# A pre-norm layer of windowed attention and a ternary feed-forward: probability times value four steps behind the scores, ternary transposes moved, prologue interleaved

## The diff under test

`LAG` goes from 3 to 4, so `attend` runs a step later, ScalarE copies `oo[0]` out in step 0 of the next phase, GpSimd's order follows, and one `attend` more stands behind the last phase. The four groups of ternary transposes stand behind output tile 2, and the first threshold step is one phase earlier. In the prologue VectorE's statistics of the second half run inside the first norm, the first head's scale steps inside the second, the reduction of the third weight load stands earlier, and TensorE's first two blocks are made by parts, both blocks in turn.

```diff
-        LAG = 3
+        LAG = 4
...
@@ GpSimd
             def phase(p, a, work):
+                if a == 1:
+                    globalnorm(p)
+                if not (p is 0 and a == 0):
+                    outputs(p - 1 + a, 1 - a, 0)
+                work()
                 if not (p is 0 and a == 0):
                     outputs(p - 1 + a, 1 - a, 1)
-                work()
-                if a == 0:
-                    globalnorm(p)
-                outputs(p, a, 0)
...
@@ ScalarE
-                    if s == 4 + LAG and follows:
-                        outcopy(p, a, 0)
+                    if s == 0 and not (p is 0 and a == 0):
+                        outcopy(p - 1 + a, 1 - a, 0)
                     if s == LAG and not (p is 0 and a == 0):
                         outcopy(p - 1 + a, 1 - a, 1)
...
             root(1, slice(0, ST // 2))
+            root(7, slice(ST // 2, ST))
+            act.wait_ge(s_z, 1)
+            nc.scalar.activation(sd[:, 0:1], ph[:, 0, 0, 0:1], ACT.Exp).then_inc(s_warm, 1)
             act.wait_ge(s_inv, 5)
...
-            ternarycopy(0)
             lasthigh(0)
-            ternarycopy(1)
             lasthigh(1)
-            ternarycopy(2)
-            ternarycopy(3)
+            for i in range(4):
+                ternarycopy(i)
...
@@ VectorE
+                    if p is LAST and a == 0 and s == 7:
+                        thresholds(0)
                     if not follows:
-                        if s == 0:
-                            thresholds(0)
...
-            firststats(0)
-            largest(0, 48)
-            dve.wait_ge(s_id, 2)
-            firstnorm(0, head0)
-            firstbroad(4, 0)
-            firstbroad(5, 0)
-            scorescale(0, 0)
+            def secondstats(i):
+                if i == 0:
+                    dve.wait_ge(s_x[1], 16)
+                stats(4 + i)
+
+            def firsthead(i):
+                if i == 0:
+                    largest(0, 48)
+                    normed(0)
+                    normed(1)
+                    dve.wait_ge(s_id, 2)
+                    firstbroad(0, 0)
+                    normed(2)
+                    firstbroad(1, 0)
+                    normed(3)
+                    firstbroad(2, 0)
+                elif i == 3:
+                    firstbroad(4, 0)
+                    firstbroad(5, 0)
+                    scorescale(0, 0)
+
+            dve.wait_ge(s_x[0], 16)
+            for t in range(4):
+                stats(t)
+            aggregate(range(4), 1, 4)
+            dve.wait_ge(s_ln2, 1)
+            rownorm(slice(0, 4), 1, 0, secondstats)
+            aggregate(range(4, 8), 2, 8)
+            dve.wait_ge(s_ln2, 2)
+            rownorm(slice(4, 8), 2, 6, firsthead)
             weightlo(0, MK)
             weightlo(1, MQ)
             xtlo(0, 0, 0)
             xtlo(1, 1, 0)
+            for t in range(4, 8):
+                normed(t)
             largest(1, 48)
-            firststats(1)
-            firstnorm(1, head1)
+            firstbroad(0, 1)
+            firstbroad(1, 1)
+            blocklo(None, None, 0, FIRST[0], 0, n=0)
+            firstbroad(2, 1)
+            blocklo(None, None, 1, FIRST[1], 0, n=1)
+            xtlo(2, 0, 1)
             firstbroad(4, 1)
             firstbroad(5, 1)
-            xtlo(2, 0, 1)
             xtlo(3, 1, 1)
+            largest(0, 96)
...
             least(0, 0, 1, wait=False)
-            largest(0, 96)
...
@@ TensorE
-                        if s >= 6:
-                            ternary_transposes(s - 6)
...
+            transpose_xn(0, 0, 0, 4)
+            transpose_xn(1, 1, 0, 4)
+
+            def firstkeys():
+
+                def part(n, c, lw, lx):
+                    return mm(bk[n], wsp[:, 0, lw, (MK, MQ)[n], c, :], xT[:, c, lx, 0:512],
+                              start=c == 0 and lw == 0 and lx == 0, stop=c == KC - 1 and lx == 1)
+
+                for n in range(2):
+                    for c in range(KC):
+                        pe.wait_ge(s_whi, n + 1)
+                        pe.wait_ge(s_xthi, c + 1)
+                        part(n, c, 0, 0)
+                for n in range(2):
+                    pe.wait_ge(s_wlo, n + 1)
+                    for c in range(KC):
+                        part(n, c, 1, 0)
+                for n in range(2):
+                    for c in range(KC):
+                        pe.wait_ge(s_xtlo, c + 1)
+                        last = part(n, c, 0, 1)
+                    last.then_inc(s_pj, 1)
+                    if n == 0:
+                        lay(1)
+
+            firstkeys()
+            for i in range(2, 4):
+                pe.wait_ge(s_xtlo, i - 1)
+                transpose_xn(i, i % 2, 1, 8)
+            spread(1)
+            pe.wait_ge(s_wsp, 1)
...
             phase(LAST, 1, LASTB, False)
+            attend(LAST, 1, 4)
             attend(LAST, 1, 5)
...
             output(2, range(NH))
+            for i in range(4):
+                ternary_transposes(i)
             output(3, range(NH))
-            ternary_transposes(2)
-            ternary_transposes(3)
             output(4, range(NH))
```

More of the change, by code:

```diff
@@ L500, in _ @@
             phase(LAST - 1, 0, lambda: nexthead(NH - 2, 0, blk(LAST - 1, 0, 0)))
+            globalnorm(LAST - 1)
             rowscales(NH - 1, 1)
@@ L505, in _ @@
             nc.gpsimd.tensor_tensor(woz[:, :], wom[:, :], invv[:, :], ALU.mult).then_inc(s_womx, 1)
+            outputs(LAST - 1, 0, 0)
             split(NH - 1, 1, blk(LAST - 1, 1, 0))
@@ L646, in _ @@
                 xthi(i, i, 0)
-            root(7, slice(ST // 2, ST))
             blockhi(0, 0, FIRST[0], 0)
-            act.wait_ge(s_z, 1)
-            nc.scalar.activation(sd[:, 0:1], ph[:, 0, 0, 0:1], ACT.Exp).then_inc(s_warm, 1)
             blockhi(1, 1, FIRST[1], 0)
@@ L981, in normed @@
                                 ALU.mult).then_inc(s_xn, 1)
[L984 to L995, removed]
             def weightlo(i, m):
@@ L1023, in _ @@
             xtlo(1, 1, 0)
+            for t in range(4, 8):
+                normed(t)
             largest(1, 48)
-            firststats(1)
-            firstnorm(1, head1)
+            firstbroad(0, 1)
[4 more added lines that the diff above has]
+            xtlo(2, 0, 1)
             firstbroad(4, 1)
             firstbroad(5, 1)
-            xtlo(2, 0, 1)
             xtlo(3, 1, 1)
+            largest(0, 96)
             for i, name in enumerate(FIRST[:-1]):
-                if i:
+                if i > 1:
                     blocklo(None, None, i % 2, name, 0, n=i)
```

## The computation

```python
x = x + attn(_layernorm(x))          # x: 1024 tokens x 256
x = x + ffn(_layernorm(x))

def attn(h):                         # 16 heads of 128
    q, k, v = h @ Wq, h @ Wk, h @ Wv
    # a key counts if |i - j| < 32, or if i or j is one of the first 16 tokens
    attn = softmax(q @ k.T * 128 ** -0.5 + mask)
    return (attn @ v) @ Wo

def ffn(h):                          # 256 -> 1024 -> 256
    # w1q, w2q: clip(round(w / mean|w|), -1, 1)
    return gelu(h @ w1q.T + b1) @ w2q.T + b2
```

## Where the time went without the edit

| what | value |
|---|---|
| median of 3 runs | 396.9 us (396.35 to 402.36) |
| the profiled execution's own time | 394.96 us |
| its span | 393.0 us |
| TensorE matmul busy | 341.1 us (87%) |
| VectorE busy | 284.8 us (72%) |
| ScalarE busy | 228.2 us (58%) |
| GpSimd busy | 184.3 us (47%) |
| TensorE busy from 130 to 170 us | 37.9 of 40 us |
| TensorE busy from 310 to 320 us, granted clock | 6.0 of 10 us, 0.66 |
| chain that ended last | PE 53%, DMA 10%, DVE 10%, issue 8%, SPq 5%, ACT 5% |

### One profiled run, no edit

The page is one execution under the profiler, slowest core; times in us unless marked ns, Lnnn a source line. Parts: engine busy times, 40 slices in busy tenths (PEclk is TensorE's granted clock), DMA queues, the critical chain, the costliest instruction groups (busy, mean ns, idle before and its releaser), DMA issues.

```text
span 393.0 us, 12295 instructions
## 1 busy us (share of the span) xinstructions
PE 341.1 (87%) x4309; PEld 257.6 (66%) x4309; DVE 284.8 (72%) x920; ACT 228.2 (58%) x605; POOL 184.3 (47%) x211
## 2 busy tenths in 40 slices
PE   0677989898998999899899988979988599999976
PEld 0354758667775867667586775748567488875745
DVE  5968767786787778678777878695876981546681
ACT  1246866675777768477777867584775230425170
POOL 4242346284465728536472853764988900300300
PEclk9999989999999999899999999898999979999999
DMA  8703565545455454445545454654545110000002
GB/s 243 212 7 78 103 119 63 118 64 125 88 117 121 79 120 78 111 86 112 128 75 118 84 120 99 168 129 108 114 79 90 28 28 2 0 2 0 29 0 82
DMA packets 95536, 34.66 MB, mean 88 GB/s; under 512 B 74896, under 2 KB 95504, under 8 KB 95504
## 3 DMA queue, kind: packets, MB, share of 16 engines
q1 hardware_dynamic: 94688, 33.84, 40.7%
q10 hardware_dynamic: 816, 0.39, 0.4%
HBM read 11.67 MB, written 1.05 MB: 32 GB/s over the span
## 4 chain that ended last, share of the span: by engine, by line
PE 53%; DMA 10%; DVE 10%; issue 8%; SPq 5%; ACT 5%; POOL 0%; DVEq 0%; ACTq 0%; POOLq 0%
PE pj L1150 11%; PE oo L1189 9%; PE pj L1157 7%; DMA pt<-ph 5%; DMA vext<-v 5%; PE pj L1283 5%; PE tp L1174 4%; SPq L336 3%; PE ss L1174 3%; PE tp L1283 3%; PE pj L1196 3%; PE oo L1434 2%; DVE ph L807 2%; PE pj L1210 2%; DVE ot L1086 1%
## 5 line engine op out<-in xcount | busy, mean ns | idle before, releaser
L1150 PE MATMUL pj<-xT,wsp 128*128 128x512 f16 x384 | 97.7, 392 | 2.4 <-DVE xT L758 1.5
L1189 PE MATMUL oo<-pt,v 128*128 128x128 f16 (+1 forms) x384 | 42.7, 220 | 22.8 <-issue 10.7
L1150 PEld LDWEIGHTS pj<-xT,wsp 128*128 128x128 f16 x384 | 35.4, 100 | 35.9 <-issue 3.9
L472 POOL CAST ot<-of 128x512 f32 (+3 forms) x30 | 18.4, 615 | 78.1 <-ACT of L588 78.1
L1157 PE MATMUL pj<-wsp,xT 128*128 128x128 f16 x768 | 49.4, 222 | 0.0
L794 DVE CUSTOM_DVE_ANT_0 tp<-tp,mask,sc 128x208 f32<-128x208 f32 x64 | 28.1, 439 | 24.7 <-PE tp L1174 23.8
L1157 PEld LDWEIGHTS pj<-wsp,xT 128*128 128x128 f16 x768 | 45.6, 99 | 0.2
L1189 PE MATMUL oo<-pt,vext 80*128 80x128 f16 (+1 forms) x384 | 43.3, 222 | 0.0
L1189 PEld LDWEIGHTS oo<-pt,v 128*128 128x128 f16 x384 | 23.1, 97 | 24.5 <-issue 22.8
L572 ACT ACTIVATE tp<-tp,mn 128x208 f32<-128x208 f32 x64 | 26.1, 408 | 21.6 <-DVE mn L794 21.1
L475 POOL TENSOR_TENSOR ot<-of,ot 128x512 f32 (+3 forms) x30 | 34.2, 1141 | 7.5 <-POOL ot L472 7.5
(11 more groups left out here) (173 smaller groups left out, 751.7 us busy)
## 6 DMA issues: line engine op xcount, KB each, us to landing
vext<-v SPq DMA_DIRECT2D x32, 112.0 KB, 2.3
wo_st<-in_L_attn_Wo_dram SPq DMA_DIRECT2D x1, 2048.0 KB, 11.4
wst<-in_L_attn_Wk_dram SPq DMA_DIRECT2D x15, 128.0 KB, 2.3
wst<-in_L_attn_Wq_dram SPq DMA_DIRECT2D x15, 128.0 KB, 2.3
wst<-in_L_attn_Wv_dram SPq DMA_DIRECT2D x15, 128.0 KB, 2.4
x_sb<-_attn_hidden_states_dram SPq DMA_DIRECT2D x2, 512.0 KB, 5.3
vext<-v SPq DMA_DIRECT2D x32, 32.0 KB, 2.2
pt<-ph SPq DMA_TRANSPOSE x64, 3.1
```

What stands on the lines that cost most here:

```text
L472: nc.gpsimd.tensor_copy(o[:, 0, :], of[:, quad, lo:512]).then_inc(s_ohi, 1)
L1150: last = mm(bk[bank], wsp[:, a, lw, m, c, :], xT[:, c, lx, i * 512:(i + 1) * 512], start=n == 0, stop=n == len(passes) - 1)
L1189: last = mm(dst, w, m, start=i == 0, stop=i == 5)
```

## Expected

The prediction took TensorE to bound the kernel, losing 20.1 us in pauses ahead of PV; 396.9 - 15.5 - 2.5 + 1.5 - 0.5 gave nearly 380, forecast as 380.5 us, range 373 to 389.

## Measured

New time over old: 0.9297, so faster.

The changed kernel takes 368.78 us (median of 4 runs, 367.56 to 369.95) against 396.8 us before (396.35 to 402.36): a ratio of 0.9297, 95% interval 0.9254 to 0.9341. It is 28.0 us faster; 380.5 us was forecast, with a range of 373 to 389, so the direction held and the size did not. The two profiled executions have spans of 393.0 and 365.8 us, 27.2 us apart.

The account below looks back on a forecast made before the run.

Parts of the forecast that it names:

- The mechanism: Loop, ahead of PV: with PV four steps behind, waits come one step (some 1.9 us) later, covering nearly all of 1.2 to 1.4 us apiece.
- 15.5 us kept of 20.1: Loop: of 20.1 us that TensorE idles ahead of PV (10.7 issue, 9.4 vext), 15.5 us were counted as saved.
- the discount: Loop: only 15.5 of 20.1 us of pauses counted as gain, since some idle time should come back elsewhere.
- the sum: Whole kernel: 396.9 - 15.5 (loop pauses) - 2.5 (prologue) + 1.5 (transposes) - 0.5 (threshold), nearly 380 us.
- Prologue, 2.5 us less: Before the loop: second half's transposes start at 22.28 us behind norm steps that could run earlier; about 2.5 us less.
- Tail, 1.0 us more in all: Behind the loop: the 4.46 us ternary wait goes, little gained before 320 us; plus 1.5 us for transposes, 0.5 given back.
- two groups of transposes that slide ahead of output tile 3: Tail: two groups, 1.03 us each, make output tile 3's residual and norm come later; plus 1.5 us.
- the earlier threshold: Tail: the first threshold step, moved one phase earlier, gives back 0.5 us.

## Afterwards

### Why the prediction was too small

**The main cause: PV (the matmuls of probabilities times values, `attend`) one step later takes away the pauses of TensorE, and with them the half clock.** Alone, with the order of the copies that it needs, the later PV made the kernel 7.2% faster (ratio 0.9282), and the whole change 7.0% (0.9297). In the loop, from the first transpose of the weights' maxima `am` to that of `tq` in the last phase, TensorE idles 4.5 us in place of 23.2, and its matmuls are busy 235.4 us in place of 242.6. With the prologue and the ternary order changed and PV left three steps behind, the kernel took 395.9 us against 400.3 us before on the same chip (ratio 0.9892) and kept its pauses.

- *The mechanism: the waits for the pt transposes and for vext are asked for one step of some 1.9 us later, which covers them.* Right. The wait for vext went from 9.4 us to none, the pauses put down to issue from 10.7 to 1.4 us; those put down to the pt transposes, 2.6 us before, did not fall (3.5 us). With only the copies of `oo` moved, and PV three steps behind, 21.0 us of such pauses stayed.
- *15.5 us kept of 20.1, as some idle time should come back elsewhere.* Sized too low. The loop lost 18.7 us of idle time, 0.9 of it a wait for `tq` at its end and the other 17.8 nearly all ahead of PV; in the middle of it nothing came back, since TensorE is busy all of 31.05 us of a pair. VectorE, with 26.5 us in such a pair, and ScalarE, with 24.8, had room, as forecast; the discount had no row behind it.
- *The step that failed: the sum took a pause to be worth its idle time alone, and held no term for the clock.* The loop also lost 7.2 us of busy time. In the loop before, pauses of 1.46 to 2.58 us had stretches of 3.4 us at 1.2 GHz behind them or around their end, four in the trace. The same blocks of matmuls took 5.2 us longer there than in the run with filled pauses; that is the clock's part. The other 2.0 us are busy time at the full clock: a pair of heads with no low clock was busy 31.46 us and is now busy 31.05, in part since without a pause the scores overlap the matmuls behind them; and 0.3 us of PV have only moved behind the loop. The page before already had the sign of it, matmuls of 512 columns at a mean of 392 ns and slices of the clock below full; after the change the mean is 379 ns. The run that filled the pauses with 65 needless matmuls shows the cause: the clock stayed at 1.00 in the loop, and the kernel took 391.5 us against 400.3 us before on that chip (ratio 0.979, interval 0.9718 to 0.9862). The Trainium skill, TensorE: Matmul & The Clock Gate, section "HAM oscillation — how this bites in real kernels", says that waits for a DMA between bursts of matmuls can put the array back to 1.2 GHz again and again. The traces here agree in kind, with four stretches in the loop before and none after. The waits of the page's case were of some 3 to 5 us, and each had a cold start behind it; here pauses of 1.46 to 2.58 us were enough, and others of 1.50 and 1.94 us had none, and these measurements decide.
- *Prologue, 2.5 us less.* Nearly right: the loop begins 3.2 us earlier, at 28.22 us in place of 31.46, and as early with PV three steps behind. The transposes of the second half start at 19.99 us in place of 22.28, and the third reduction of `am` stands at 23.08 us, ahead of the first scores.
- *Tail, 1.0 us more in all: 1.5 for two groups of transposes that slide ahead of output tile 3, less 0.5 for the earlier threshold.* Right by the trace in size: 1.9 us more behind the transpose of `tq`, and the wait of 0.9 us for `tq` just ahead of it gone. The sum came out, its parts did not, and that is luck: the 1.03 us for each group were read at the half clock, and at the full clock two groups take 1.06 us, while a new wait of 1.72 us for VectorE, told below, was not in the sum. Tile 6 of PV, counted from the transpose of `tq`, comes 1.4 us earlier (21.9 us in place of 23.3), but the transposes of the second norm come 1.8 us later (44.6 us in place of 42.8).

Sum of the parts: forecast -15.5 - 2.5 + 1.0 = -17.0 us; measured in the spans -18.7 - 7.2 - 3.2 + 1.9 = -27.2 us. Of the 10.2 us between them 5.2 are the clock, 2.0 the busy time that went at the full clock, 2.3 the discount on the pauses ahead of PV (17.8 for 15.5) and 0.7 the prologue; the tail, counted with the wait for `tq`, came as forecast.

The tail of the changed kernel, in order of time (start, length, engine, line; idle time before in brackets):

```profile
285.99 0.78 DVE L807 SCALAR_TENSOR_TENSOR ph<-tp,ri,ph 128x208 f16<-128x208 f32 x2 [0.50 <-ACT ph L583]
...
286.96 2.74 PE L1290 MATMUL pj<-wo_sp,ot 128*128 128x256 f16 x12 [4.39 <-POOL wo_sp L463]
...
290.04 0.50 PE L1196 MATMUL oo<-pt,v 128*128 128x128 f16 x3 [0.34 <-DMA pt<-ph]
...
293.13 6.38 PE L1290 MATMUL pj<-wo_sp,ot 128*128 128x256 f16 x57 [1.72 <-DVE ot L1077]
...
299.35 1.06 PE L1299 MATMUL ss<-identh,xT 128*128 128x128 f16 x16
...
300.24 1.06 PE L1299 MATMUL tp<-identh,xT 128*128 128x128 f16 x16
301.14 5.40 PE L1290 MATMUL pj<-wo_sp,ot 128*128 128x256 f16 x48
...
306.58 0.48 DVE L1060 SCALAR_TENSOR_TENSOR x_sb<-pj,wo,x_sb 128x256 f32<-128x256 f32 x1 [10.47 <-PE pj L1290]
```

The wait for ternary weights, 4.46 us before, became one of 4.39 us for the last output weights of GpSimd: the pause moved, and the clock still falls once there. Behind it stands a new wait of 1.72 us for VectorE's low part of the last head, and four groups of transposes (1.8 us, 299.35 to 301.14) ahead of output tile 3, whose sum and norm follow at 306.58 us. Those two are the 1.9 us and more. With PV alone moved, the ternary wait stayed (5.25 us) and the wait for VectorE's low part was 0.27 us; with all but PV changed, a wait of 5.91 us for a pt transpose stood in that place. So the pause moves with the order of the work, and the wait of 1.72 us stands in neither: it comes only with both together, and whether the prologue or the ternary order has a part in it was not tried alone.

### What to carry to other kernels

Where the saturated engine has a short pause at the same place of every stage, ahead of work that reads a DMA's result, ask for that result one stage later before anything is made faster: here it took no new buffer and was worth 7%. The Trainium skill, Perfetto Trace Analysis, section "Optimization Strategy", says that such regular bubbles can mean that buffers have run out; here they did not, as the same buffers served PV four steps behind. And price a pause of TensorE by the granted clock around it too: compare the busy time of two stages with the same matmuls (32.85 us at a clock of 0.95 and 31.46 us at 1.00 here), and add the difference to what the pause itself costs.

### What the runs showed that was not expected

- Not every pause brings the half clock: 1.94 us before 55.60 us did, 1.94 us before 92.54 us did not. The kernel before also scatters more (396.35 to 402.36 us) than the changed one (367.56 to 369.95 us); its 13 runs beside the experiments had mean clocks from 0.957 to 0.974, those with only PV moved 0.986 to 0.994. That the clock makes all of the scatter is argued, not shown.
- Needless matmuls in pauses made a kernel faster: 65 of 512 columns, 16.1 us of TensorE's time, for a ratio of 0.979.
